# Fused cross-attention and feed-forward block: low halves on VectorE, and a new order of steps, prologue, loads and passage

### What is the reference?

```python
def attention(x, c):                      # x is layer-normalised
    q = heads(x @ Wq.T + bq)
    k, v = heads(c @ Wkv.T + bkv)         # interleaved in the last axis
    q, k = rms_norm(q, q_gamma), rms_norm(k, k_gamma)
    attn = softmax(einsum("bhnd,bhmd->bhnm", q, k) / sqrt(8))
    return merge(einsum("bhnm,bhmd->bhnd", attn, v))

def ffn(x):                               # x is layer-normalised
    h = fix8(einsum("bsd,df->bsf", x, w1) + b1)     # round to 1/256
    h = fix8(piecewise_linear_gelu(h))              # 32 segments on [-4, 4]
    return fix8(einsum("bsf,fd->bsd", h, w2) + b2)

x = x + attention(layernorm(x), ctx)
x = x + ffn(layernorm(x))
```

### Which lines change?

`lows` moves from GpSimd to VectorE, directly behind the cast of the same step, in all 16 steps. From step 5 on the scale of x comes, as that of x2 did, through ScalarE's logarithm and exponential and no longer from a power on GpSimd; `rms_inv` gets two buffers. VectorE's and GpSimd's order within a step changes. In the prologue the value bias is laid out by ScalarE, and the bias splits stand elsewhere. w1 and w2 are loaded ahead of the steps; the last row of w1 is spread by a matmul and no longer by a 256 KB load. In the passage the last k is transposed by TensorE and copied by ScalarE, two copies move to VectorE, and the output of the last three steps stands later, among the first groups. The core of the diff, in the order loads, GpSimd, VectorE, TensorE:

```diff
             load_c(2, 0)
             guarded(sp, guard)
+            load_x(4)
+            sp.dma_start(w1[:], w1_d).then_inc(S["w1_loaded"], 16)
+            sp.dma_start(w2[:], w2_v).then_inc(S["w2_loaded"], 16)
             for s in range(STEPS):
+                if runs(s + 5, STEPS):
+                    load_x(s + 5)
                 if runs(s + 3, STEPS):
                     load_c(s + 3, (s + 1) % 2)
-                if runs(s + 4, STEPS):
-                    load_x(s + 4)
-                if s == 3:
-                    sp.dma_start(w1[:], w1_d).then_inc(S["ffw_loaded"], 16)
-                if s == 4:
-                    sp.dma_start(w1_last[:], w1_d[DIM - 1:DIM, :].to_broadcast([P, FF])).then_inc(S["ffw_loaded"], 16)
-                if s == 5:
-                    sp.dma_start(w2[:], w2_v).then_inc(S["ffw_loaded"], 16)
...
             def scale_x(s):
-                pool.wait_ge(S["x_rstd"], s + 1)
+                if s < X_POW:
+                    pool.wait_ge(S["x_rstd"], s + 1)
+                    by = x_rstd_t[:]
+                else:
+                    pool.wait_ge(S["rms_ready"], s - 1)
+                    by = rms_inv[s % 2][:, X_AT:X_AT + 2]
...
             def step(i):
+                if runs(i - 2, STEPS):
+                    residual(i - 2)
+                variances(i)
+                if runs(i + 4, STEPS):
+                    centre_x(i + 4)
+                    scale_x(i + 4)
+                if runs(i + 3, STEPS):
+                    shift(i + 3)
...
+            def lows(s):
+                wait(dve, "hi_ready", s + 1)
+                v.tensor_tensor(low_slot[s % 2], qk_hat[:].rearrange("p w t (h d) -> p w (t h) d", d=DH), high_slots[s % 2][:, :, :, 0, :],
+                                ALU.subtract).then_inc(S["lo_ready"], 1)
...
             def step(i):
-                if runs(i + 1, STEPS):
-                    normalise(i + 1)
-                    highs(i + 1)
-                if runs(i - 3, STEPS):
-                    ln2_statistics(i - 3)
-                if runs(i + 4, STEPS):
-                    ln_statistics(i + 4)
-                if runs(i - 4, STEPS):
-                    norm_x2(i - 4)
-                if runs(i + 2, STEPS):
-                    mean_square(i + 2)
-                    bias_v(i + 2)
-                if runs(i - 2, STEPS) and i < STEPS - 3:
-                    heads_out(i - 2)
+                mean_square(i + 2)
+                if runs(i + 5, STEPS):
+                    ln_statistics(i + 5)
+                if runs(i - 2, STEPS):
+                    heads_out(i - 2)
+                normalise(i + 2)
+                highs(i + 2)
+                lows(i + 2)
+                bias_v(i + 2)
+                if runs(i - 2, STEPS):
+                    ln2_statistics(i - 2)
                 if runs(i - 3, STEPS):
+                    norm_x2(i - 3)
...
             mean_square(0)
             ln_statistics(2)
...
-                    setup(v.tensor_copy(bv_rep[rows, :, gg, :], kv[rows, 8 * gg + half:8 * gg + 8:2, :, 1]), then=False)
-            bias_v(0)
-            step(-1)
+            normalise(0)
+            highs(0)
+            lows(0)
+            bias_v(0)
+            ln_statistics(3)
...
+            heads_out(STEPS - 4)
             round_first(0)
-            ln2_statistics(STEPS - 5)
             f_split(0, 0)
-            heads_out(STEPS - 4)
+            ln2_statistics(STEPS - 4)
             norm_x2(STEPS - 5)
-            ln2_statistics(STEPS - 4)
-            heads_out(STEPS - 3)
+            dve.wait_ge(S["x2_t"], 2)
+            v.tensor_scalar(x2T[1][:], bank_in, FIX, None, ALU.mult).then_inc(S["x2_t_copied"], 1)
+            dve.wait_ge(S["pv_done"], STEPS - 2)
+            dve.wait_ge(S["out_back"], STEPS - 3)
+            v.tensor_copy(outT[:].rearrange("p t g n -> p (t g n)"), bank_o).then_inc(S["outT_copied"], 1)
             norm_x2(STEPS - 4)
-            ln2_statistics(STEPS - 3)
             round_first(1)
             f_split(0, 1)
-            norm_x2(STEPS - 3)
-            heads_out(STEPS - 2)
...
             pe.wait_ge(S["x2_t_copied"], 1)
-            for c in range(2):
-                hidden_first(0, c)
+            hidden_first(1)
+            pe.wait_ge(S["lo_ready"], STEPS)
+            for c in range(2 * KT):
+                last = t_.transpose(bank_turn_k[:, P * c:P * c + P], side(1, 1)[:, P * c:P * c + P], ident16[:])
+            last.then_inc(S["k_turned"], 1)
             pv(STEPS - 4)
```

More of the change, by code:

```diff
@@ L147, in xattn_ffn @@
         ms_ln = sb("ms_ln", [P, RC])
-        rms_inv = sb("rms_inv", [P, RC])
+        rms_inv = [sb(f"rms_inv{k}", [P, RC]) for k in range(2)]
         qk_hat = sb("qk_hat", [P, 2, 2, DIM])
@@ L312, in turn_parts @@
                 wait(sp, "scores_ready", 4 * (s - 1))
-                for which in range(2):
+                for which in range(2 if s < STEPS - 1 else 1):
                     sp.dma_start_transpose(partsT[s % 2][:, which, :, :, :].rearrange("p t k n -> p (t k) n"),
@@ L390, in scale_x, with variances @@
             def scale_x(s):
-                pool.wait_ge(S["x_rstd"], s + 1)
+                if s < X_POW:
[4 more added lines that the diff above has]
+                    by = rms_inv[s % 2][:, X_AT:X_AT + 2]
                 pool.wait_ge(S["xn_centred"], s)
-                scale(xn[:], x_rstd_t[:], 2, "xn_ready")
+                scale(xn[:], by, 2, "xn_ready")
             def rate_y(s):
                 wait(pool, "ln2_stats", s + 1)
[L399 to L402, removed]
-                else:
[L404 to L408, removed]
+                wait(pool, "y_rstd", s - Y_LAST - 1)
+                g.tensor_scalar(var_eps[:, 2:4], stats[s % 2][:, 2:4, 2], 1.0 / DIM, LN_EPS, ALU.mult, ALU.add).then_inc(S["y_var"], 1)
+                pool.wait_ge(S["y_var"], s - Y_LAST)
+                wait(pool, "xn2_ready", 2 * (s - 1))
+                g.tensor_tensor(y_rstd_t[s % 2][:], var_eps[:, 2:4], minus_half[:, 2:4], ALU.pow).then_inc(S["y_rstd"], 1)
+            def variances(i):
+                first, last = 0, 2
+                if runs(i + 5, STEPS):
+                    wait(pool, "ln_stats", i + 6)
+                else:
+                    first = 2
+                if runs(i - 2, STEPS):
+                    wait(pool, "ln2_stats", i - 1)
+                    last = 4
+                wait(pool, "ms_logged", i + 3)
+                g.tensor_scalar(ms[:, X_AT + first:X_AT + last], stats[i % 2][:, first:last, 2], DH / DIM, DH * (LN_EPS - RMS_EPS),
+                                ALU.mult, ALU.add).then_inc(S["var_ready"], 1)
             def shift(s):
@@ L471, in _ @@
             guarded(pool, guard, clear_parts)
-            for i in range(-1, STEPS + 1):
+            for i in range(-2, 1):
+                opening(i)
+            shift(3)
+            for i in range(1, STEPS - 3):
                 step(i)
+            for s in range(STEPS - 5, STEPS - 3):
+                residual(s)
+                rate_y(s)
             def f_interpolate(gr, u):
@@ L484, in f_interpolate @@
                 g.tensor_tensor(y_raw[u][:], g_lo[n % 3][:], y_raw[u][:], ALU.add).then_inc(S[f"gelu{u}_done"], 1)
-            step(STEPS + 1)
-            for gr in range(GROUPS - 1):
+            residual(STEPS - 3)
+            f_interpolate(0, 0)
+            rate_y(STEPS - 3)
+            residual(STEPS - 2)
+            f_interpolate(0, 1)
+            residual(STEPS - 1)
+            for gr in range(1, GROUPS - 1):
                 f_interpolate(gr, 0)
-                if gr == 0:
-                    step(STEPS + 2)
+                if gr <= 2:
+                    rate_y(STEPS - 3 + gr)
                 f_interpolate(gr, 1)
@@ L587, in _ @@
             copy_in(1)
+            act.wait_ge(S["bkv_loaded"], 16)
+            kv = bkv_rep[:].rearrange("p (h d e) -> p h d e", d=DH, e=2)
+            for half in range(2):
+                rows = slice(64 * half, 64 * half + 64)
+                for gg in range(2):
+                    a.activation(bv_rep[rows, :, gg, :], kv[rows, 8 * gg + half:8 * gg + 8:2, :, 1], ACT.Copy).then_inc(S["bv_ready"], 1)
             blank_v(3)
@@ L654, in _ @@
                 exps(STEPS - 3, i)
+            act.wait_ge(S["k_turned"], 1)
+            act.wait_ge(S["scores_ready"], 4 * (STEPS - 2))
+            a.activation(partsT[1][:, 1, :, :, :].rearrange("p t k n -> p (t k n)"), bank_turn_k, ACT.Copy).then_inc(S["k_copied"], 1)
             copy_outT(STEPS - 4)
[L656 to L661, removed]
+            for s in range(STEPS - 2, STEPS):
+                for i in range(4):
+                    exps(s, i)
             a.preload_act_table(ACT.Gelu)
             gelu_low(0, 0)
-            copy_outT(STEPS - 2)
             gelu_high(0, 0)
@@ L710, in ln_statistics @@
                 wait(dve, f"x_loaded{s % 2}", (s // 2 + 1) * 16)
-                wait(dve, "xn_ready", s - 2)
+                wait(dve, "xn_centred", s - 2)
```

(53 more changed lines are left out.)

151 lines of the change are left out of this document (77 added, 74 removed).

### What did one profiled run look like?

How to read it: one execution, slowest core, us unless ns; L and a number is a source line. 1 busy time by engine, 2 the same in 40 slices (tenths; PEclk the granted TensorE clock), 3 DMA queues, 4 the chain that set the end, 5 groups by cost and what they waited for, 6 DMA issues and landing times.

```text
span 198.8 us, 7434 instructions
## 1 busy us (share of the span) xinstructions
PE 164.8 (83%) x3021; PEld 126.2 (63%) x3021; DVE 165.3 (83%) x303; ACT 132.9 (67%) x214; POOL 117.9 (59%) x158
## 2 busy tenths in 40 slices
PE   6949869969999989989998879495877898985573
PEld 3738657847887767878866554463645676653572
DVE  6565676793999999997998576979999999989892
ACT  4334368754788767768867786675858888979411
POOL 7562568783788888988844226373444465754530
PEclk9975999996999999999999699879999999999999
DMA  5616269999599966955789000000101021020103
GB/s 139 123 57 127 76 119 139 170 190 177 134 140 133 153 149 133 140 109 109 110 109 107 5 3 0 3 2 0 53 0 53 0 58 53 0 56 0 53 0 106
DMA packets 48283, 16.33 MB, mean 82 GB/s; under 512 B 34711, under 2 KB 47992, under 8 KB 48249
## 3 DMA queue, kind: packets, MB, share of 16 engines
q1 hardware_dynamic: 47954, 15.66, 46.6%
q10 hardware_dynamic: 294, 0.20, 0.4%
HBM read 5.36 MB, written 2.10 MB: 38 GB/s over the span
## 4 chain that ended last, share of the span: by engine, by line
DVE 27%; issue 24%; PE 18%; POOL 15%; ACT 7%; DMA 4%; SPq 3%; DVEq 1%; POOLq 0%; ACTq 0%
POOL y_raw L484 8%; DVE xn_all L730 5%; DVE split L922 3%; PE banks_p L1117 3%; DVE v_blk L764 3%; DVE act_q L943 3%; DMA partsT<-parts 2%; DVE qk_hat L743 2%; DVE banks_p L929 2%; PE banks_p L1086 2%; ACT hz L610 2%; PE banks_p L1071 2%; SPq L314 2%; PE banks_p L1076 2%; ACT probs L545 2%
## 5 line engine op out<-in xcount | busy, mean ns | idle before, releaser
L484 POOL TENSOR_TENSOR y_raw<-g_lo,y_raw 128x1024 f32<-128x1024 f32 x15 | 35.5, 2369 | 27.7 <-DVE split L922 26.9
L545 ACT ACTIVATE probs<-banks_s 128x512 f32<-128x512 f32 x64 | 35.7, 598 | 5.0 <-PE banks_s L1101 5.0
L1213 PEld LDWEIGHTS banks_p<-w,act_q 128*128 128x128 f32 x224 | 27.7, 198 | 6.3 <-DVE act_q L943 6.1
L1213 PE MATMUL banks_p<-w,act_q 128*128 128x128 f32 x224 | 29.2, 285 | 1.6 <-DVE act_q L943 1.6
L1198 PE MATMUL banks_s<-x2T,w 128*128 128x512 f32 x56 | 27.1, 608 | 0.2 <-ACT x2T L603 0.2
L618 ACT ACTIVATE g_lo<-split,gelu_low_at 128x1024 f32<-128x1024 int16 x16 | 18.4, 1148 | 8.8 <-DVE split L922 8.7
L429 POOL TENSOR_TENSOR x_all<-x_all,attn 128x256 f32<-128x256 f32 x16 | 12.6, 786 | 18.5 <-DVE attn L776 18.5
L1117 PEld LDWEIGHTS banks_p<-probs,v_blk 128*32 128x32 f32 x1024 | 16.2, 112 | 10.6 <-ACT probs L545 6.1
L1117 PE MATMUL banks_p<-probs,v_blk 128*32 128x64 f32 x1024 | 19.1, 224 | 4.6 <-issue 2.1
L626 ACT ACTIVATE banks_p<-split,gelu_high_at 128x1024 f32<-128x1024 int16 x16 | 17.9, 1117 | 6.7 <-DVE y_raw L937 6.6
L422 POOL TENSOR_TENSOR parts<-qk_hat,parts 128x512 f16<-128x512 f32 x16 | 18.6, 1164 | 5.7 <-DVE parts L752 5.7
(11 more groups left out here) (112 smaller groups left out, 357.9 us busy)
## 6 DMA issues: line engine op xcount, KB each, us to landing
x_all<-in_x_dram SPq DMA_DIRECT2D x16, 128.0 KB, 3.6
c_in<-in_ctx_dram SPq DMA_DIRECT2D x16, 128.0 KB, 3.7
out_dram<-x_all SPq DMA_DIRECT2D x7, 256.0 KB, 2.3
partsT<-parts SPq DMA_TRANSPOSE x32, 4.5
w<-in_L_ffn_w_dram SPq DMA_DIRECT2D x2, 256.0 KB, 4.4
w_last<-in_L_ffn_w_dram SPq DMA_DIRECT2D x1, 256.0 KB, 3.5
out_dram<-x_all SPq DMA_DIRECT2D x2, 128.0 KB, 1.9
wkv_raw<-in_L_xattn_Wkv_dram ACTq DMA_DIRECT2D x1, 128.0 KB, 2.6
```

The costliest lines, as they stand in the source:

```text
L484: g.tensor_tensor(y_raw[u][:], g_lo[n % 3][:], y_raw[u][:], ALU.add).then_inc(S[f"gelu{u}_done"], 1)
L545: a.activation(probs[s % 2][i][:].rearrange("p t g n -> p (t g n)"), bank_s(i), ACT.Exp).then_inc(S["probs_ready"], 1)
L1213: last = t_.matmul(out, act_q[u][:, c, P * t:P * t + P], w2[:, CH // UNITS * u + c, :], start=False, stop=(u == UNITS - 1 and t == GT - 1 ...
```

### How fast was the old version?

| | before |
|---|---|
| median of 3 runs | 199.29 us (198.53 to 199.63) |
| the profiled execution's own time | 200.57 us |
| its span | 198.8 us |
| TensorE matmul busy | 164.8 us (83%) |
| VectorE busy | 165.3 us (83%) |
| ScalarE busy | 132.9 us (67%) |
| GpSimd busy | 117.9 us (59%) |
| mean granted clock of TensorE, as a share of full speed | 0.957 |

### What was expected?

VectorE was taken to set the pace where the change acts most often, the steady attention step. Steps +2.5, prologue -3.5, loads -2.3 and passage -1.5 summed to -4.8 us, giving 194.5 us, between 190.0 and 199.8.

### Faster or slower?

The edit saved 4.7% of the run time.

The kernel after took 190.11 us (median of 4 runs, 188.98 to 190.87), the kernel before 199.46 us in the same comparison (198.53 to 199.98). The ratio is 0.9531 with a 95% interval of 0.9471 to 0.9592: faster by 4.7%, or 9.35 us. Two later repeats of the kernel after, on two different chips, gave 188.09 and 188.87 us, the first with a ratio of 0.9497 (0.941 to 0.9583).

The account below looks back on a forecast made before the run.

Parts of the forecast that it names:

- the feed-forward groups behind the passage keep their pace: Feed-forward groups after the passage: claimed to keep their pace, with no term for them in the sum.
- The steps: Steady attention steps, where VectorE sets the pace: one more low-halves pass, partly won back, +0.2 us net each, +2.5 over 12.
- The cost of the low halves: VectorE's added 512-element pass in the steady step: 0.68 us like the normalise, less some overlap, about 0.65.
- What came back: Steady step: the two xn_all operations take 1.50 us together beside GpSimd's low halves, 1.00 otherwise; GpSimd also loses its powers.
- The passage: From attention to feed-forward: VectorE's wait for transposes back gone, two copies of about 0.7 us each added, net -1.5 us.
- a wait of 3.02 us: In the passage, VectorE's wait for TensorE's transposes back, counted as gone through the new order.
- The prologue: Before the steps: value-bias copies, value eviction and similar work leave the way of the first two normalises, about -3.5 us.
- The stall near 45 us: Near steps 3 to 5: 256 KB loads of w, w_last and w2 leave, VectorE's idling counted as gone, -2.3 us.
- the 2.30 us for the squares: VectorE's idling for the squares near steps 3 to 5, counted as gone with the 256 KB loads, -2.3 us.

### Why was the prediction right on the side and too timid in size?

194.5 us were forecast, between 190.0 and 199.8; 190.11 us were measured. The side was right, the sum was 4.4 us short. That the measured time still lies inside the range, by 0.11 us, is luck: two repeats of the kernel after took 188.09 and 188.87 us.

**The main cause of the gain is an order, not a removed piece of work: in the feed-forward groups VectorE's normalisation of x2 no longer runs beside GpSimd's interpolation, an addition of 128x1024 numbers that takes 2.36 us.** Each pair of these normalising operations took 2.67 us in groups 1 and 2 of the kernel before and 0.59 us after. With that normalisation alone moved ahead of VectorE's split of the next group's values, for which the interpolation waits, the kernel before went from 197.51 to 194.30 us, a third of the gain; with it alone put back behind the split in the kernel after, where three steps are normalised in the groups, the pairs took 2.66 us again and the kernel 194.96 us instead of 188.87. No other part that was put in or put back alone moved the time by as much as these 6.1 us. The profile shows how: the interpolation waits for the split, so whatever VectorE does right behind the split has the interpolation beside it. The pair in the kernel before began at 133.36, the interpolation at 133.59; it ended at 135.95 and the pair at 136.03. The pair doesn't slow down in proportion, it ends when the other is over; with the order put back, all three pairs ended 0.08 to 0.09 us behind the interpolation. The Trainium skill says the same ("SBUF — State Buffer", section "Who interferes with whom"): VectorE and GpSimd share a pair of ports; a VectorE operation in a mode that uses two ports, as tensor_scalar can be, contends for that pair, and whoever issues first holds it for the whole instruction while the other is blocked. The trace agrees, with an end 0.08 us behind GpSimd's.

**That the feed-forward groups behind the passage keep their pace was the step that failed.** The forecast put this term at nothing without a reason. By the trace it is 4.2 us between group 0 and group 4 and 1.2 us behind that, together 5.4 of the 9.35 us gained, and the sum with it would have been 189.1 us. The place of the x2 normalisation is the larger part of it, 3.25 us between groups 0 and 4 in the trace with that alone moved. The rest was also legible in the full diff, though neither move is in the excerpt above: ScalarE's rounding of the down projection moved ahead of its rounding of the hidden layer. With that alone undone the kernel took 191.14 us against 188.87, 2.4 us of it in the groups by the trace, VectorE waited 0.37 us for the rounding in each of the later groups, and the last groups took 8.51 us instead of 8.04 to 8.21. I looked for gains where VectorE was shown idle and not at operations that were longer than their like.

**The steps: +0.2 us each were forecast, +2.5 in all; measured were +0.07 for one (5.76 against 5.69 us) and +0.5 from step 7 to step 15.** The cost of the low halves was sized right (0.69 us). What came back was sized too small: I took 1.00 us for the pair of x2 operations without the low halves beside it, but those ran beside it there too, from 69.95 to 71.11 us; alone the pair takes 0.58 to 0.59, so 0.92 us came back and not 0.50. That would make the step shorter; it isn't, because the cast, the mean of the squares and one statistic each take 0.11 to 0.14 us more from start to start in the new order, for a reason that wasn't looked for. With only the low halves moved, the step was 5.79 us against 5.69, and the kernel no faster (199.68 against 197.51 us). The move the change is named for gains nothing in the steps.

**The passage: -1.5 us forecast, -2.0 measured from the normalise of step 15 to the first operation of group 0, but about half of that is the trace compared.** The granted clock there was 0.66 from 110 to 115 us in the kernel before; in two other executions of the same passage at 1.00 it took 15.83 and 16.12 us, not 17.09, against 14.8 to 15.1 in three of the kernel after. I credited the new order and counted a wait of 3.02 us as gone; that wait left, but one of 1.91 us for the first hidden-layer matmuls came in its place. Moving only the low halves already shortened the stretch to 15.19 us, 0.6 to 0.9 us at the same clock, and putting them back on GpSimd in the kernel after lengthened it from 15.06 to 17.85, in part at a granted clock of 0.69. The last step's transposes wait for its low halves, and on VectorE they stand directly behind the cast. How much is left for the new order wasn't separated; the output of steps 13 and 14, too, only moved from the passage into the groups.

**The prologue: -3.5 us forecast, -3.5 in the trace; that the two numbers agree is luck.** Normalise and cast of step 0 put ahead of the bias copies alone were worth about 1.5 us (197.09 against 198.67 us). In the traces compared the first normalise isn't earlier at all (11.78 and 11.87 us), because the first projection ran at half speed in that of after; where it ran at full speed in both, it came 1.1 to 1.4 us earlier. TensorE's clock, at 0.71 and 0.61 from 10 to 20 us in the kernel before, accounts for up to 2.4 us: that much earlier came the second normalise in an execution at a clock of 1.00 with only the low halves moved. Over three traces with the old prologue and seven with the new, some with small alterations, the normalise of step 2 stood at 23.75 to 26.17 and at 21.59 to 23.85 us: the new prologue gains, 2.5 us by the means, but 3.5 is one pair of traces.

**The stall near 45 us: -2.3 us forecast for the loads that left; the cause was wrong.** The profiled execution did lose 2.4 us less there (8.89 to 6.50 us from step 5's normalise to step 6's), but with 256 KB loads put back among the steps it was 5.98 us, and in another execution of the old code there, with the old loads, 6.11. TensorE stops at that place with no wait that the profile names, for 1.91 us in the profiled kernel before and 1.18 us after, and in the former the mean granted clock of the next 5 us was 0.66. One profiled execution's accident was booked as a property of the kernel. Whether the loads cost anything elsewhere isn't shown: the traces put it at nothing behind step 7, the times, not taken side by side, leave it open within 4 us.

What remains unsettled: these parts were measured on different chips, some by doing and some by undoing, so they needn't add up to the whole. Best settled are the groups, whose 5.4 us every trace repeats; the 4 us left of the gain lie ahead of them, in prologue, steps and passage, where two executions of the same code differed by 2.7 us (group 0 at 118.08 and at 115.43).

### What carries over to other kernels?

Compare the length of one operation with that of its like elsewhere in the trace before looking for idle time: a VectorE operation that waits for GpSimd was shown as busy here, and a length of 2.67 us instead of 0.59 was the hint. Where GpSimd's long operation is released by a VectorE operation, short VectorE work that it would hold up belongs ahead of the releasing operation. A wait that is seen in one profiled execution is no term of a sum until a second execution shows it: the 2.30 us for the squares were 0.34 and 1.27 us in two others. The same holds for a stage that is compared between two single traces.

### What was not expected of the hardware?

After the same idle time of 2.5 us, in the same code, TensorE ran the next projection once at full speed (0.69 us for the pair) and once at half (1.22 us). In all eleven traces TensorE stopped between two matmuls of one series at about 40 to 45 us, for 0.47 to 1.91 us, with no wait that the profile names. What it waited for wasn't tried.
